# One brand product moved up on VectorE, and ScalarE's small-column copies moved behind the transposed rows

### Which function is being tuned?

```python
feat[rows, off + idx] = 1.0              # nine ids, plus price / 1000 in the last column
logit_dense = feat @ w_dense + b_dense
logit_fm = 0.5 * sum(square(feat @ fm_v) - square(feat) @ square(fm_v), axis=1)
deep_in = concatenate([table_i[id_i] for nine tables] + [price], axis=1)   # 77 columns
h = relu(deep_in @ W1 + b1)              # 256
h = relu(h @ W2 + b2)                    # 128
h = relu(h @ W3 + b3)                    # 64
return logit_dense + logit_fm + (h @ Wo + bo)[:, 0]
```

### What does the change do?

VectorE works the brand block of the third pair (g = 2) right after its last one-hot, ahead of the duplicate tests, the price terms and the weights of the gathered rows; before it came behind them. The weights of the gathered rows (`weights_of_rows`) now come in turn 1, behind that turn's `h1b` and brand block, and the first `machine` call, for groups 0 and 1, moves from turn 1 to turn 2. On ScalarE `small_features(g + 1)` is issued in turn g, behind `xt_copy(g)` and `h3_relu(g - 1)`; before, `small_features(g + 2)` was issued at the end of turn g, ahead of `xt_copy(g + 1)`. The arithmetic and the instructions are the same ones.

```diff
-MACHINE_AFTER = {1: (0, 1), 3: (2, 3), 5: (4, 5), 6: (6,), 7: (7,), 8: (8,)}
+MACHINE_AFTER = {2: (0, 1), 3: (2, 3), 5: (4, 5), 6: (6,), 7: (7,), 8: (8,)}
...
                 if g >= 1:
                     h3_relu(g - 1)
+                    if g + 1 < GROUPS:
+                        small_features(g + 1)
                 h1_relu(g, 0)
                 if g < SHARED:
                     h1_relu(g, 1)
                 if g == 0:
                     one_hot(15)
                 h2_relu(g)
-                if g + 2 < GROUPS:
-                    small_features(g + 2)
             h3_relu(GROUPS - 1)
...
             one_hot(12)
             one_hot(14)
+            brand_block(2)
             _, compared = weights_of_features()
             price_terms()
-            m = weights_of_rows(compared)
-            dve.wait_ge(dve_done, m)
-            for g in range(GROUPS):
+            for g in range(1, GROUPS):
                 if g >= SHARED:
                     h1b(g)
                 if g + 2 < GROUPS:
                     brand_block(g + 2)
+                if g == 1:
+                    m = weights_of_rows(compared)
+                    dve.wait_ge(dve_done, m)
                 if g == GROUPS - 2:
```

### What did one profiled run look like?

The page is one execution under the profiler, slowest core; times in us unless marked ns, Lnnn a source line. Parts: engine busy times, 40 slices in busy tenths (PEclk is TensorE's granted clock), DMA queues, the critical chain, the costliest instruction groups (busy, mean ns, idle before and its releaser), DMA issues.

```text
span 57.8 us, 1199 instructions
## 1 busy us (share of the span) xinstructions
PE 46.6 (81%) x420; PEld 34.3 (59%) x422; DVE 34.0 (59%) x121; ACT 24.0 (41%) x70; POOL 31.9 (55%) x39
## 2 busy tenths in 40 slices
PE   1999999989999601999899699699699796969420
PEld 0343477877784501898479489499486674748120
DVE  1129989999379993039905007956019959576610
ACT  0554168839725105200623642650842634535310
POOL 4077777777777767777776777776774000000000
PEclk9999999999999996555599999999999999999995
DMA  0698222222223122323222222232113100000000
GB/s 0 100 301 281 12 12 13 11 24 15 15 15 12 13 11 18 15 13 15 12 24 12 13 12 16 12 21 13 13 22 16 8 0 0 0 0 0 0 6 6
DMA packets 2183, 1.60 MB, mean 28 GB/s; under 512 B 1025, under 2 KB 1921, under 8 KB 2177
## 3 DMA queue, kind: packets, MB, share of 16 engines
q0 software_dynamic: 1024, 0.54, 17.5%
q1 hardware_dynamic: 720, 0.49, 3.3%
q10 hardware_dynamic: 432, 0.49, 2.7%
HBM read 1.51 MB, written 0.01 MB: 26 GB/s over the span
## 4 chain that ended last, share of the span: by engine, by line
PE 72%; DVE 11%; ACT 8%; issue 4%
PE psH L745 16%; PE psX L782 13%; PE psF L714 9%; PE psH L755 8%; PE psH L768 6%; ACT h L363 6%; PE psH L757 6%; PE psF L719 4%; PE psH L695 4%; PE psH L776 3%; PE psId L695 2%; DVE hot L548 1%; DVE dup L530 1%; DVE terms L435 1%; DVE same L522 1%
## 5 line engine op out<-in xcount | busy, mean ns | idle before, releaser
L314 POOL DMA_INDIRECT Z<-user_rec,ridx x16 | 15.7, 980 | 6.4 <-issue 4.3
L314 POOL DMA_INDIRECT Z<-item_rec,ridx x16 | 15.5, 970 | 4.9 <-issue 4.9
L745 PE MATMUL psH<-XT,w_sb 101*128 101x256 f32 (+1 forms) x36 | 10.1, 408 | 2.8 <-ACT XT L354 2.8
L572 DVE TENSOR_SCALAR h<-psH,facts_sb 128x256 f32<-128x256 f32 (+1 forms) x8 | 3.6, 450 | 12.9 <-PE psH L745 12.9
L363 ACT ACTIVATE h<-psH,facts_sb 128x256 f32<-128x256 f32 (+1 forms) x9 | 4.1, 450 | 12.0 <-PE psH L757 12.0
L745 PEld LDWEIGHTS psH<-XT,w_sb 101*128 101x128 f32 x36 | 6.3, 205 | 3.7 <-issue 3.2
L782 PE MATMUL psX<-still 128*128 128x512 bf16 x23 | 7.2, 480 | 1.3 <-DVE still L421 1.2
L714 PE MATMUL psF<-part,hot 125*128 125x100 bf16 x96 | 7.4, 213 | 0.0
L768 PE MATMUL psH<-h,w_sb 128*64 128x128 f32 x32 | 4.1, 307 | 3.9 <-ACT h L363 3.9
L358 ACT ACTIVATE h<-psH,facts_sb 128x256 f32<-128x256 f32 (+1 forms) x10 | 4.5, 453 | 5.1 <-PE psH L745 5.0
L755 PE MATMUL psH<-h,w_sb 128*128 128x256 f32 (+1 forms) x18 | 6.2, 427 | 0.4
(11 more groups left out here) (85 smaller groups left out, 66.4 us busy)
## 6 DMA issues: line engine op xcount, KB each, us to landing
w_sb<-weights ACTq DMA_DIRECT2D x1, 288.0 KB, 4.2
emap<-spread SPq DMA_DIRECT2D x1, 256.0 KB, 3.9
Z<-user_rec,ridx POOLq DMA_INDIRECT x16, 3.2
Z<-item_rec,ridx POOLq DMA_INDIRECT x16, 2.9
tab<-tables ACTq DMA_DIRECT2D x1, 153.0 KB, 3.1
slot_sb<-slots SPq DMA_DIRECT2D x1, 128.5 KB, 2.9
ids<-ints SPq DMA_DIRECT2D x1, 72.0 KB, 3.9
facts_sb<-facts ACTq DMA_DIRECT2D x1, 35.0 KB, 2.1
```

The costliest lines, as they stand in the source:

```text
L314: pool.indirect_dma_start(out=Z[:, t, at:at + REC], out_offset=None, in_=table, in_offset=bass.IndirectOffsetOnAxis(ap=ridx[:, f, t:t + 1] ...
L745: nc.tensor.matmul(psH1[c][:, 0:SIZES[g] * P], w1s[:, c * P:(c + 1) * P], XT[:, tokens(g)], start=True, stop=True).then_inc(h1_done, 1)
```

### What were the times without the change?

| | before |
|---|---|
| median of 3 runs (lowest, highest) | 60.19 us (59.82 to 60.8) |
| the profiled execution's own time | 59.76 us |
| span of the profiled execution | 57.8 us |
| mean granted TensorE clock | 0.928 of full |
| TensorE matmul busy | 46.6 us (81%) |
| TensorE weight load busy (overlaps matmul) | 34.3 us (59%) |
| VectorE busy | 34.0 us (59%) |
| GpSimd busy | 31.9 us (55%) |
| ScalarE busy | 24.0 us (41%) |
| share of the chain that ended last: TensorE, VectorE, ScalarE, issue | 72%, 11%, 8%, 4% |

### Did it help?

Change in run time: -6.8%.

| | before | after |
|---|---|---|
| median of the timed executions | 60.03 us (59.82 to 60.8, 4 runs) | 56.62 us (55.67 to 57.21, 4 runs) |
| profiled execution: own time, span | 59.76 us, 57.8 us | 56.13 us, 54.0 us |
| mean granted clock of the profiled execution | 0.928 | 0.972 |
| end of the opening filling products | 7.60 us | 8.35 us |
| transposes of group 1 | 17.88 us | 18.62 us |

The ratio is 0.9322, with a 95% interval of 0.9205 to 0.944. That is 4.1 us off 60.03, or 56.1 us on the scale of the prediction's 60.19. The ratio, here and in the experiments, leaves out executions more than 1.5% above the fastest of their kernel, among them the two of the kernel after at 57.12 and 57.21 us, whose mean granted clock was 0.93; the plain medians hold them all.

The account below looks back on a forecast made before the run. Turn 2 could start about 5.0 us earlier, but the gathers' unchanged pace bounds the gain: 3.2 us at group 6, plus 0.4 hidden wait, minus 0.3 for small columns, 3.3 us off 60.19, or 56.9 us; range 56.2 to 58.4 us.

Parts of the forecast that it names:

- the 2.77 us gap in turn 1 would go: Turn 1: TensorE's 2.77 us wait for ScalarE's copy of the transposed rows goes, with product moved up and copy out of queue.
- the half clock would not come without the gap, and turn 2 start 5.0 us earlier: Layer 1 to next transposes: 4.72 us against some 2.5 at full clock; turn 2 about 2.8 + 2.2 = 5.0 us earlier.
- the gathers would let group 6's transposes come only 3.2 us earlier: Group 6's last gather, issued at 38.02 us, lands at 41.1 us; its transposes, at 44.29 us, gain only 3.2 us.
- 0.4 us of a later wait would be hidden behind them: While TensorE waits for gathered rows, the second layer's ReLU finishes, hiding some 0.4 us of a later wait.
- the small columns of group 8 would cost 0.3 us before a ReLU: Group 8's small columns now stand before a ReLU in a short turn and cost about 0.3 us.
- the sum read from one trace could be taken off the median: The sum of 3.3 us was taken off 60.19 us, giving 56.9 us.
- new waits could make the clock fall late and bring 61.3 us: Behind the gathers: two turns at half clock cost 2 x 2.2 us, time 61.3 us; chance of ending slower 0.03.

### Why was the prediction right in kind and a little short?

The main cause of the measured outcome: TensorE no longer stands still for 2.77 us in turn 1, and therefore keeps its full clock behind it. From the transposes of group 1 to those of group 2 the kernel became 5.17 us shorter. The gathers, which GpSimd issues every 1.25 us as before, let 3.6 us of it through in the two profiled executions, and 4.1 us by the ratio. With the gap left in place and only filled with idle products, the kernel took 57.69 us instead of 60.16 us, 2.3 us less by the ratio; that part of the turn was the clock.

The forecast was 56.9 us, with a range of 56.2 to 58.4 us, from the sum 3.2 + 0.4 - 0.3 = 3.3 us off 60.19. The ratio gives 56.1 us (55.4 to 56.8 us by its interval), just under the range; the plain median of all four executions, 56.62 us, lies inside it. Step by step:

- **That the 2.77 us gap in turn 1 would go.** Right. Layer 1 of turn 1 waited 2.77 us before and has no wait now. Not seen in the prediction: the gap was held by two links, VectorE's order and ScalarE's. With ScalarE's part of the change alone the ratio was 0.9374, with VectorE's alone 0.9256, with both 0.9322; the intervals of about 0.01 to either side overlap.
- **That the half clock would not come without the gap, and turn 2 start 5.0 us earlier.** Right: the turn was 5.17 us shorter.
- **That the gathers would let group 6's transposes come only 3.2 us earlier.** Right: 44.29 to 41.03 us, 3.26 us. The waits were forecast as about 1 us each at groups 5 and 6, and were 0.26 and 1.27 us, in an execution whose start was 0.74 us later. With four early gathers left out, which brought all later ones forward, the kernel took 54.51 us and these waits were gone.
- **That 0.4 us of a later wait would be hidden behind them.** Right: while TensorE waited for rows, the second layer's ReLU finished, so that layer 3 began at once, and the transposes of group 7 came 48.21 - 44.48 = 3.73 us earlier, 0.47 us more than those of group 6.
- **That the small columns of group 8 would cost 0.3 us before a ReLU.** Wrong. This is the term that was mis-sized: it measured 0.01 us. The copies ran from 46.04 us while TensorE was still at layer 1, and the ReLU started at 46.20 us, 1.72 us after the transposes; before it was 1.71 us. Without this term the sum is 3.6 us, and the two profiled executions differ by 59.76 - 56.13 = 3.63 us. (At the last VectorE instruction they differ by 55.54 - 52.03 = 3.51 us, as the last two products ran at half clock in the kernel after and took 0.58 us instead of 0.38 us.)
- **That the sum read from one trace could be taken off the median.** The prediction gave no reason for it, and it is what is left of the miss: 4.1 us by the ratio against 3.6 us. The trace of before was of a quick execution, 59.76 us against a median of 60.19, and of the kernel after the ratio holds only the profiled execution at 56.13 us and one at 55.67 us. Part of it can be the start. In the trace of before the opening products ended at 7.60 us; in other traces of these kernels they ended between 7.10 and 8.60 us. Without the wall of the gathers a late start is passed on: in the kernel with the gap filled they ended 1.00 us later, and ScalarE's copy of turn 1's transposed rows came 0.99 us later (23.39 against 22.40 us). The wall swallows it: the start of the kernel after was 0.74 us later and group 6 still came at 41.03 us. So the gain on a usual execution would be larger than on the quick one. That this makes the other 0.4 us or so is argued and not measured by itself, and the interval of the ratio, 3.4 to 4.8 us, is too wide to tell it from scatter.
- **That new waits could make the clock fall late and bring 61.3 us.** That time did not come; the longest of the four executions took 57.21 us. In the traces waits of 1.27 and 1.33 us were followed by full clock, and in the profiled execution of after the clock fell only at about 51 us. But two of the four executions, at 57.12 and 57.21 us, had a mean granted clock of 0.93, which is 7 to 8 us at half clock against 3 us in the profiled one (an estimate from mean clock and span). They have no trace, so where their clock fell, and whether a new wait did it, stays open.

### What carries over to other kernels?

A wait that stops TensorE can cost twice, the time itself and the half clock behind it; here it was 2.77 us and 2.3 us. Read in the trace how far the next steady stream, such as gathers, lies behind before you book the whole gain: the last issue plus its flight gives the earliest time of whoever needs it. Where a gap hangs on two queues in a row, mending one of them may be enough; here either order alone brought the gain within the intervals.

### What was not expected of the hardware?

The 20 opening products of 512 columns took between 5.91 and 7.41 us in eight traces of kernels whose code is the same there. Single ones took from 0.38 to 0.63 us; the median was 0.38 us in the two shortest stretches and 0.63 us in the three longest. The profile's row of granted clock showed full speed in that stretch all the time. The Trainium skill says in "TensorE: Matmul & The Clock Gate", What's actually happening, that the same kernel shows a different number of cold matmuls (those at half clock) from run to run. The changing share of long products in our traces agrees with it, though the profile's row of granted clock does not show it.

In the two traces in which the opening products were shortest (6.00 us with ScalarE's part alone, 5.91 us with the gap filled, each the first profile of its kernel), TensorE stood still for 0.46 us before its first real product. In both the granted clock was at half from about 11 us to about 24.7 us, and the executions took 61.77 and 62.53 us. None of the other six traces had that wait, and none had a half clock there. A gap of 0.46 us went with a fall of the clock at the start, while 1.27 and 1.33 us later in the kernel did not; two traces don't show whether it was the gap.
